# Third-layer attention: the query/key scaling and splitting go to GpSimd, the copy of the turned probabilities to VectorE

## The diff under test

Three operations of the third layer's attention change their engine. The copy of the turned probabilities from PSUM to SBUF goes from ScalarE to VectorE, after the lower part of the outputs in each step. The scaling of a query/key pair and the lower part of its split go from VectorE to GpSimd; the high part stays on ScalarE. GpSimd's list is scale(0), scale(1), split(0), scale(2), split(1), and so on: scale(q+1) is always ahead of split(q). The wait of GpSimd for the end of the turns, behind its first weight scalings for the next stage, is gone. Semaphore counts and the loads are as before: the load of pair q waits until split(q-2) is done.

```diff
-        pt_copied = sig("pt_copied", "act")
+        pt_copied = sig("pt_copied", "dve")
...
-        qk_scaled = sig("qk_scaled", "dve")
+        qk_scaled = sig("qk_scaled", "pool")
...
-        qk_lo_done = sig("qk_lo_done", "dve")
+        qk_lo_done = sig("qk_lo_done", "pool")
...
@@ act_att2
-            def copy(g, n):
-                i = GSTEPS * g + n
-                act.wait_ge(pt_ready.sem, s.pr + i + 1)
-                if real(i - 2, s.n):
-                    act.wait_ge(pv_done.sem, s.pv + i - 1)
-                nc.scalar.activation(pt2[:, n % 2, :, :], bank[2][:, :].rearrange("p (k q) -> p k q", k=2), ACT.Copy)\
-                  .then_inc(pt_copied.sem, 1)
...
-                    if real(i, s.n):
-                        copy(g, n)
@@ dve_att2
-            def scale_qk(g, e):
-                q = 8 * g + e
-                dve.wait_ge(qk_in[e % 2].sem, s.qi[e % 2] + 64 * g + 16 * (e // 2 + 1))
-                half, _, _ = place(2 * e)
-                v = qk_raw[:, e % 2, :, :]
-                nc.vector.tensor_tensor(v, v, rms[:, :, at(half)], ALU.mult).then_inc(qk_scaled.sem, 1)
-
-            def split_qk(g, e):
-                dve.wait_ge(qk_hi_done.sem, s.qh + 8 * g + e + 1)
-                nc.vector.tensor_tensor(qk_lo[:, e % 2, :, :], qk_raw[:, e % 2, :, :], qk_hi[:, e % 2, :, :].bitcast(F32),
-                                        ALU.subtract).then_inc(qk_lo_done.sem, 1)
+            def copy(g, n):
+                i = GSTEPS * g + n
+                dve.wait_ge(pt_ready.sem, s.pr + i + 1)
+                if real(i - 2, s.n):
+                    dve.wait_ge(pv_done.sem, s.pv + i - 1)
+                nc.vector.tensor_copy(pt2[:, n % 2, :, :], bank[2][:, :].rearrange("p (k q) -> p k q", k=2))\
+                  .then_inc(pt_copied.sem, 1)
...
                     if real(i - 2, s.n):
                         low_part(g + (n - 2) // GSTEPS, (n - 2) % GSTEPS)
-                    if n % 2 == 0 and real(8 * g + n // 2 + 2, s.q):
-                        split_qk(g + (n // 2 + 2) // 8, (n // 2 + 2) % 8)
-                    if n % 2 == 1 and real(8 * g + n // 2 + 3, s.q):
-                        scale_qk(g + (n // 2 + 3) // 8, (n // 2 + 3) % 8)
+                    if real(i, s.n):
+                        copy(g, n)
...
+        def pool_att2(pool, s):
+            def scale_qk(g, e):
+                q = 8 * g + e
+                pool.wait_ge(qk_in[e % 2].sem, s.qi[e % 2] + 64 * g + 16 * (e // 2 + 1))
+                half, _, _ = place(2 * e)
+                v = qk_raw[:, e % 2, :, :]
+                nc.gpsimd.tensor_tensor(v, v, rms[:, :, at(half)], ALU.mult).then_inc(qk_scaled.sem, 1)
+
+            def split_qk(g, e):
+                pool.wait_ge(qk_hi_done.sem, s.qh + 8 * g + e + 1)
+                nc.gpsimd.tensor_tensor(qk_lo[:, e % 2, :, :], qk_raw[:, e % 2, :, :], qk_hi[:, e % 2, :, :].bitcast(F32),
+                                        ALU.subtract).then_inc(qk_lo_done.sem, 1)
+
+            def body(g):
+                for e in range(8):
+                    if real(8 * g + e + 1, s.q):
+                        scale_qk(g + (e + 1) // 8, (e + 1) % 8)
+                    if real(8 * g + e, s.q):
+                        split_qk(g, e)
+
+            groups(pool, body)
...
             barrier(pool, "rms2")
+            pool_att2(pool, att2)
             pool_up(pool, up3, True)
-            pool.wait_ge(pt_ready.sem, att2.pr + att2.n)
             pool_close(pool, norms[3])
```

## The computation

```python
q = rms_norm(hidden_states @ Wq + bq, gq)   # over all 4096 columns
k = rms_norm(hidden_states @ Wk + bk, gk)
v = hidden_states @ Wv + bv
attn = softmax(einsum('bhqd,bhkd->bhqk', q, k) / sqrt(128))
out = einsum('bhqk,bhkd->bhqd', attn, v)
return out.reshape(B, S, 4096) @ Wo + bo
```

## Baseline

| what | value |
|---|---|
| time, median of 3 (lowest, highest) | 2574.98 us (2573.65, 2577.43) |
| the profiled execution: its time, its span | 2573.65 us, 2571.9 us |
| TensorE busy | 2446.1 us, 95% |
| VectorE busy | 1633.4 us, 64% |
| ScalarE busy | 1103.0 us, 43% |
| GpSimd busy | 618.1 us, 24% |
| mean granted TensorE clock | 0.983 |
| the changed stage, start of its first and last scaling of a pair | 1486.20 us, 2075.69 us |
| one scaling or lower-part pass of VectorE over 128x1024 | 1.22 us |
| ScalarE's copy of 128x512 turned probabilities | 0.60 us |

### Its profile

One profiled execution on the slowest core, in us unless ns is written; L12 is line 12 of the kernel. 1 busy time (PEld: TensorE's weight loads), 2 busy tenths in 40 slices (PEclk: granted clock), 3 DMA queues, 4 the chain that ended last, 5 costly groups with the idle time before them and its releaser, 6 DMA issues. The chain is left out here.

```text
span 2571.9 us, 40791 instructions
## 1 busy us (share of the span) xinstructions
PE 2446.1 (95%) x14448; PEld 1956.8 (76%) x14448; DVE 1633.4 (64%) x2390; ACT 1103.0 (43%) x2158; POOL 618.1 (24%) x453
## 2 busy tenths in 40 slices
PE   5989999999969989999999999999999999999799
PEld 4767777778846668888888878888888877888566
DVE  5886567864487775545454467777777776543576
ACT  3323145443236533223333366666666654323453
POOL 3343110246230235124444400000000024430000
PEclk8999999999989999999999999999999999999899
DMA  2232264122332212224444342222222222321430
GB/s 86 62 102 82 55 120 86 30 41 43 54 83 61 44 31 45 45 90 145 143 141 146 121 124 87 83 89 90 74 69 86 74 38 39 55 44 31 101 65 34
DMA packets 404669, 195.31 MB, mean 76 GB/s; under 512 B 278856, under 2 KB 358192, under 8 KB 404542
## 3 DMA queue, kind: packets, MB, share of 16 engines
q1 hardware_dynamic: 404284, 193.10, 30.3%
q10 hardware_dynamic: 258, 0.49, 0.1%
HBM read 129.85 MB, written 44.04 MB: 68 GB/s over the span
## 5 line engine op out<-in xcount | busy, mean ns | idle before, releaser
L601 PE MATMUL banks<-xn_hi,w_hi 128*128 128x512 f32 x1264 | 496.0, 392 | 12.1 <-ACT sgf L1144 10.4
L601 PE MATMUL banks<-xn_lo,w_hi 128*128 128x512 f32 x1264 | 492.7, 390 | 0.0
L601 PE MATMUL banks<-xn_hi,w_lo 128*128 128x512 f32 x1264 | 492.6, 390 | 0.0
L601 PEld LDWEIGHTS banks<-xn_hi,w_hi 128*128 128x128 f32 x1264 | 237.8, 188 | 63.5 <-DVE w_lo L589 11.1
L601 PEld LDWEIGHTS banks<-xn_hi,w_lo 128*128 128x128 f32 x1264 | 237.6, 188 | 49.3
L601 PEld LDWEIGHTS banks<-xn_lo,w_hi 128*128 128x128 f32 x1264 | 237.8, 188 | 48.3
L589 DVE TENSOR_TENSOR w_lo<-tw,w_hi 128x512 fp32r<-128x512 f32 (+2 forms) x136 | 117.8, 873 | 201.6 <-ACT w_hi L581 201.5
L2651 DVE TENSOR_SCALAR raw<-banks,cols 128x512 f32<-128x512 f32 x128 | 103.7, 810 | 180.2 <-ACT sq L2634 180.2
L2663 POOL TENSOR_TENSOR ssq<-ssq,sq 128x512 f32<-128x512 f32 x128 | 165.3, 1291 | 183.1 <-ACT sq L2634 183.1
L467 POOL TENSOR_TENSOR nat<-nat,wscale 128x512 f32<-128x512 f32 (+1 forms) x44 | 50.8, 1161 | 651.2 <-DMA nat<-in_L_ffn_w 650.9
L1256 POOL TENSOR_TENSOR h_lo<-sgf,h_hi 128x512 fp32r<-128x512 f32 (+1 forms) x94 | 128.1, 1367 | 287.9 <-ACT h_hi L1147 287.9
(11 more groups left out here) (299 smaller groups left out, 5832.6 us busy)
## 6 DMA issues: line engine op xcount, KB each, us to landing
qk_scratch<-raw SPq DMA_DIRECT2D x64, 512.0 KB, 3.0
qk_raw<-qk_scratch SPq DMA_DIRECT2D x64, 512.0 KB, 3.8
nat<-in_L_ffn_w SPq DMA_DIRECT2D x48, 256.0 KB
head_scratch<-stage SPq DMA_DIRECT2D x16, 512.0 KB, 3.2
st_qs<-st_hi SPq DMA_DIRECT2D x64, 128.0 KB, 2.6
nat<-in_L_attn_Wq SPq DMA_DIRECT2D x32, 256.0 KB
nat<-in_L_attn_Wk SPq DMA_DIRECT2D x32, 256.0 KB
nat<-in_L_attn_Wv SPq DMA_DIRECT2D x32, 256.0 KB
```

Of the source, the lines that this page charges most:

```text
L601: mm = nc.tensor.matmul(to[half][:, :], w[0:n, j, k * P:(k + 1) * P], r, start=first and k == 0 and x == 0, stop=last and k == len(rows) - ...
```

## Timing with the edit

Slower: a run takes 0.8% more time than it did.

The changed kernel takes 2595.9 us (median of 5 executions, 2591.51 to 2602.34) against 2576.93 us for the kernel before in the same comparison (5 executions): a ratio of 1.008, 95% interval 1.0067 to 1.0093. It is slower by about 19 us. The profiled execution took 2593.06 us.

A forecast was written before the change was run, and what follows sets the result against it. TensorE, at 9.55 us per full pair, was taken to set the pace, held by GpSimd's added serial round. Full pairs 19, light pairs 28, filling 6 and loads 5 sum to 58 us, giving 2633 us, range 2592 to 2675.

The forecast's parts named there:

- TensorE sets the pace in the full steps: Third layer's attention: TensorE takes 9.55 us per pair without waits, so work leaving ScalarE and VectorE frees nothing.
- A serial chain of load, scale and lower part on GpSimd: With two buffers, every query/key pair must pay its load, scale and lower part in series on GpSimd.
- Its length, 9.9 us: Per pair on GpSimd: 0.65 + 3.8 + 2.6 + 2.6 + about 0.25 us, against TensorE's 9.55.
- 19 us over 54 full pairs: Full pairs: an excess of 0.35 us in each of some 54 adds 19 us.
- The 0.25 of hops: Between the operations of GpSimd's round for one pair: about 0.25 us added to load, issue and passes.
- 28 us for nine light pairs: Both ends of the stage, where a pair takes 6.8 us: some nine pairs lose 3.1 us each, 28 us.
- the filling: Start of the stage: the second lower part waits behind the third load and scale, adding about 6 us.
- Loads behind weight loads: Query/key loads queued behind weight loads add some 5 us more.
- The lower case: GpSimd's passes at 2.1 us make the round 8.9 us; only the two ends cost, some 20 us: 2595 us.

## Review

### Why the prediction was right on the direction and three times too high on the size

The main cause of the measured 19 us (2595.9 against 2576.93 us) is the length of GpSimd's passes over the query/key pairs: 2.4 to 2.9 us each, where VectorE took 1.22. With the same waits and the same order, but the passes cut to about 0.32 us by leaving out 15/16 of their columns (the first two pairs apart), the kernel took 2573.12 us against 2574.93 (ratio 0.9991, 0.9981 to 1.0001). The passes cost in two ways. At the start of the stage, up to its step 10, TensorE waited 10.6 us for GpSimd's lower parts, and the kernel lost 10.57 us there. At five of the six later places where TensorE takes up new value weights (every 16 steps; the group boundaries) it waited 7.8 us in all for VectorE's lower parts of these weights, which GpSimd's passes had held up; between steps 11 and 119 the kernel lost 7.55 us.

The prediction was 2633 us, in a range of 2592 to 2675, and slower at 0.92. It came slower, by 19 us where 58 were forecast; 2595.9 lies in the range, 4 us above its lower end. Step by step:

- **TensorE sets the pace in the full steps (those with values and projection), and nothing is won there.** Right in the main. A full pair of steps took 9.55 us before and 9.56 after. But relieving VectorE and ScalarE frees a little: with the passes narrow, steps 11 to 119 came 2.35 us sooner than before, since TensorE spent 0.4 us less at each group boundary, and the last eight steps 1.8 us.
- **A serial chain of load, scale and lower part on GpSimd.** Right as a mechanism. Where it ran free, in the first six rounds, the trace shows 9.16 us per pair on average, and with the lower part put ahead of the scale TensorE's wait for it fell from 10.6 to 1.8 us. That run was no faster all the same (2599.51 us), as other waits took its place.
- **Its length, 9.9 us, and so 19 us over 54 full pairs.** This is the term that failed. A full pair takes 9.55 us, so a chain longer than that costs in each pair and a shorter one in none. It measured 9.25 us on average in the full pairs, and TensorE never waited for it there: these 19 us were nothing. The two passes were nearly right (5.2 us forecast, 5.07 on average measured). The error is in the gap between them: 0.65 + 3.8 + 0.25 = 4.7 us were forecast from a lower part to the next scale, 4.18 measured. The 0.25 of hops had no row behind it, and the 0.65 from the lower part to the issue of the load was read from a single row in which the queue was busy: it was sending four weight loads from 1706.78 to 1708.87 us. The median gap to the issue was 0.17 us, in both kernels.
- **28 us for nine light pairs (without projection or values), 6 for the filling.** Mis-sized. The start as a whole cost 10.57 us where some 21 were forecast. The filling came near (4.53 against 6). The five light pairs cost 6.04 and not 15.5: they took 8.8 us each and not 9.9, and the kernel before took 7.6 and not 6.8, since it was itself held up there (its step 8 took 6.47 us, 2.24 of it waiting for its first new weights). Of the 10.57 us some 3.2 are no wait but the same matmuls at a lower clock, which the forecast did not have: the lower level was granted for 20.5 us against 13.7. The end cost nothing, against 12: GpSimd's lower parts were by then finished 5 us ahead of the scores that use them, the scores run two steps ahead of the rest, so only the last two pairs are wanted at the faster pace, and the lead was still 2.5 us at the last. The last eight steps were even 1.3 us shorter, as the waits of 1.1 us for ScalarE's copy had gone.
- **Loads behind weight loads, 5 us.** Nothing of it was seen: the largest gap from a lower part to the issue of its load was 0.52 us.
- **What was left out: VectorE and GpSimd in each other's way.** The normalisation, which nobody touched, took 0.69 us when it began with GpSimd idle and 2.13 us on average when it began in one of its passes. In the runs this is the boundary term: 7.55 us as changed, 15.51 us with the lower part put ahead of the scale, so that the two passes ran back to back, and -2.36 us with narrow ones. The Trainium skill, "SBUF — State Buffer", section "Who interferes with whom", has the rule: a VectorE instruction with two SBUF inputs and a GpSimd instruction that reads SBUF take turns, and the later one blocks until the first is done. By that rule the trace agrees: the operations with two SBUF inputs that had to wait ended 0.54 to 0.56 us after GpSimd's pass, wherever in it they began, and those that read PSUM kept their 0.47 and 0.68 us.
- **The lower case, 2595 us "if the passes came to 2.1 us".** The time landed there by luck in good part. Full pairs were indeed free, but the passes were 2.5 us and not 2.1; the end, which should then have cost, was free as well, and the boundaries, which the case did not have, brought 7.55 us.

The copy is not the cause. Moved alone to VectorE it gave 2578.88 us (ratio 1.0011, 1.0001 to 1.0020); put back on ScalarE with the rest as changed, 2602.18 us (1.0098). There TensorE waited 4.7 us for the copy, in eight places, which it did not in the changed kernel.

Two things stay open. The stage began 2.45 us later in the changed kernel's profile than before, behind the same instructions; 2.3 of it is TensorE at its lower clock for 34.1 instead of 27.3 us between 700 us and the stage, and no run explains why. Over seven profiles the stage began between 1474.83 and 1479.33 us. And how the start divides between the chain and VectorE's held operations was not isolated: narrow passes remove both.

### What to carry to other kernels

Before work is moved to an engine off the critical path, add up the serial round that the new owner of a buffer makes (load, passes, release) and compare it with the consumer's period in every phase, the light ones too; a difference of a few tenths decides, so take each gap from many pairs and not from one row. And count what the new passes do to the neighbour: a GpSimd pass over SBUF of 2.4 us held VectorE's operations with two SBUF inputs until 0.55 us after its end. It follows, though no run here tried it, that such passes belong away from the operations that TensorE waits for, or beside VectorE operations that read PSUM. An order that mends one wait can move passes onto another: with the lower part first, 3.5 us were won at the start and 8 lost at the boundaries. A wait can also cost more than its length: at the start 7.3 us of idle time came with 3.2 us of slower matmuls.

### What the runs showed of the hardware

- VectorE's operations with two SBUF inputs and GpSimd's passes over SBUF exclude each other for the whole instruction, and the wait is counted as busy: the normalisation's maximum went from 0.69 in full steps to 2.91 us, and VectorE's busy share stayed at 64% with less work. With passes back to back they alternate: two weight lower parts took 5.32 us beside two passes. A bias copy of 4 columns, from SBUF alone, was held too (0.16 us alone; 0.31, 2.29 and 2.34 us when it began in a pass, each ending 0.02 to 0.03 us after it); the reciprocal on SBUF was not (0.155 us).
- GpSimd took 2.40 us for a two-input pass over 128x1024 float32 where VectorE took 1.22, a ratio of 1.97. The Trainium skill, "GPSIMD Engine Reference", section "3.1 Elementwise — side-by-side cycle accounting", gives 4497 against 2293 ns for 2048 elements, 1.96; the trace agrees. A pass over 128x64 took 0.32 us.
- TensorE's granted clock fell from 2.4 to 1.2 GHz during a wait of 4.99 us and shortly after waits of 1.85 and 0.81 us at the start of the stage. Up to step 10 the lower level was granted for 20.5 us against 13.7 in the kernel before, and the same matmuls were busy for 66.25 against 63.02 us.
